# Graph convolution and mixture of experts on one core: all output combinations behind the last message pack, in units of two windows, with five routing groups in place of six

**Profiler page.** One profiled execution on the slowest core, in us unless ns is written; L12 is line 12 of the kernel. 1 busy time (PEld: TensorE's weight loads), 2 busy tenths in 40 slices (PEclk: granted clock), 3 DMA queues, 4 the chain that ended last, 5 costly groups with the idle time before them and its releaser, 6 DMA issues.

```text
span 1688.8 us, 25309 instructions
## 1 busy us (share of the span) xinstructions
PE 1267.3 (75%) x6960; PEld 1089.2 (64%) x6960; DVE 939.3 (56%) x3001; ACT 728.3 (43%) x1924; POOL 1100.9 (65%) x1123
## 2 busy tenths in 40 slices
PE   5797776776669973699983598986588885789892
PEld 2576665665558862588872477875477774678792
DVE  7779997676635562455553455554455554454233
ACT  5640002554546551366552355653355553542230
POOL 5227787776777637777767777776777777733113
PEclk9985556788889976899996599998699988898996
DMA  9355984449478614788753688863688855766574
GB/s 326 132 150 171 362 276 129 128 126 325 125 233 250 205 65 118 231 256 248 241 147 125 180 254 255 242 205 124 179 250 255 249 169 151 238 205 198 183 246 124
DMA packets 213013, 340.86 MB, mean 202 GB/s; under 512 B 37852, under 2 KB 140707, under 8 KB 211467
## 3 DMA queue, kind: packets, MB, share of 16 engines
q1 hardware_dynamic: 152715, 189.64, 33.9%
q0 software_dynamic: 52608, 142.00, 30.0%
q10 hardware_dynamic: 7552, 7.60, 1.5%
HBM read 263.69 MB, written 81.83 MB: 205 GB/s over the span
## 4 chain that ended last, share of the span: by engine, by line
PE 32%; POOL 22%; DVE 18%; issue 12%; ACT 10%; DMA 4%; ACTq 1%; DVEq 0%; SPq 0%; POOLq 0%
POOL ring L431 14%; PE ps L841 9%; PE ps L779 9%; PE ps L828 8%; ACT keep L931 6%; POOL slot_inputs L465 5%; DVE work L1163 4%; DVE work L1159 3%; PE ps L733 3%; DMA ring<-h_rows,recs 2%; POOL work L479 2%; ACT L956 2%; DVE work L1156 1%; POOL keep L421 1%; ACT work L956 1%
## 5 line engine op out<-in xcount | busy, mean ns | idle before, releaser
L431 POOL DMA_INDIRECT ring<-h_rows,recs x801 | 781.8, 976 | 249.3 <-issue 236.4
L931 ACT ACTIVATE keep<-lockb,coef 128x128 f32<-128x128 f32 x882 | 349.9, 480 | 313.0 <-DVE coef L1224 312.9
L779 PE MATMUL ps<-ring,S 128*128 128x256 f32 x1674 | 425.5, 413 | 24.5 <-DVE S L1231 24.5
L779 PEld LDWEIGHTS ps<-ring,S 128*128 128x128 f32 x1674 | 345.1, 209 | 83.0 <-DVE S L1231 28.1
L1231 DVE SCALAR_TENSOR_TENSOR S<-iota_row,coef,keep 128x128 f32<-128x128 f32 x882 | 293.3, 351 | 86.0 <-ACT keep L931 58.5
L828 PE MATMUL ps<-work,big 128*128 128x128 f32 x2240 | 288.4, 285 | 6.7 <-DMA big<-in_L_ffn_W_dram 5.7
L841 PE MATMUL ps<-big,work 128*128 x1120 | 270.9, 385 | 25.0 <-ACT work L956 23.4
L828 PEld LDWEIGHTS ps<-work,big 128*128 128x128 f32 x2240 | 276.5, 201 | 7.9 <-DMA big<-in_L_ffn_W_dram 6.3
L841 PEld LDWEIGHTS ps<-big,work 128*128 128x128 f32 x1120 | 204.6, 193 | 52.9 <-issue 30.4
L956 ACT ACTIVATE work<-ps,param_cols 128x128 f32<-128x128 f32 x560 | 158.0, 370 | 167.4 <-PE ps L828 166.0
L1333 DVE TENSOR_TENSOR work<-ps,b_b 128x256 f32<-128x256 f32 x140 | 59.4, 424 | 304.7 <-PE ps L841 299.2
(11 more groups left out here) (208 smaller groups left out, 1109.4 us busy)
## 6 DMA issues: line engine op xcount, KB each, us to landing
big<-in_L_ffn_W_dram SPq DMA_DIRECT2D x140, 512.0 KB, 4.8
big<-slot_inputs SPq DMA_DIRECT2D x140, 128.0 KB
slot_outputs<-work SPq DMA_DIRECT2D x140, 128.0 KB
ring<-h_rows,recs POOLq DMA_INDIRECT x801
slot_inputs<-zeros SPq DMA_DIRECT2D x2, 3456.0 KB, 29.0
h_rows<-ring SPq DMA_DIRECT2D x7, 899.5 KB, 5.2
xw<-x_rows SPq DMA_DIRECT2D x49, 128.0 KB
x_rows<-xw SPq DMA_DIRECT2D x49, 128.0 KB, 4.2
```

The lines of the kernel that those rows point to most:

```text
L431: g.indirect_dma_start(places[q][:, u, :], None, h_dram, bass.IndirectOffsetOnAxis(ap=idx[:, half * UN + u, 0:1], axis=0)).then_inc(gather ...
L779: pe.matmul(ps[:, w % 2, 0:D], S[:, t % NS, :], places[place_of[i]][:, u, 0:D], start=(c == 0), stop=(c == COLS - 1)).then_inc(messages_up, 1)
L931: act.activation(keep[:, i % 2, u, :], lockb[:, w % NLOCKB, :], ACT.Identity, scale=coef[:, i % 2, 5, u:u + 1], bias=coef[:, i % 2, 4, u:u ...
```

**Old kernel.**

- time, median of 3 runs: 1689.78 us (1688.43 to 1691.18)
- the profiled execution: its time, its span: 1690.58 us, 1688.8 us
- TensorE busy: 1267.3 us (75%)
- VectorE busy: 939.3 us (56%)
- ScalarE busy: 728.3 us (43%)
- GpSimd busy: 1100.9 us (65%)
- granted TensorE clock, mean: 0.852
- DMA: 340.86 MB, mean 202 GB/s

**Task.**

```python
# graph layer: 6250 nodes, 106250 edges sorted by dst, 256 features
h = x @ W_eff.T
msg = edge_weight[:, None] * h[src]
msg = jnp.where(mask0[:, None], 0.0, msg)
x2 = x + segment_sum(msg, dst, num_segments=n) + b
# mixture of experts: 8 experts, 256 -> 512 -> 256, top 2 of 8
top_vals, top_idx = jax.lax.top_k(logits, K)
w = jax.nn.softmax(top_vals, axis=-1)
for e in range(E):
    h = gelu(xn @ W1[e] + b1[e])
    y_e = h @ W2[e] + b2[e]
    y = y + y_e * w_full[..., e, None]
out = x2 + y
```

**Change tried.** Every output gather and combination now stands behind the last pack. The windows of a group are taken in units of two (26 units), each of them with one load of x2, four gathers, one turn of VectorE and one store; a slot takes at most two units. The first three units stand ahead of the last group's dispatch. Their buffers (three units deep) no longer lie in the work area but in the places of the ring that the last packs leave free; the work area gives the room to 24 instead of 16 normalised windows. The groups are 14, 12, 9, 7 and 7 windows instead of 6, 10, 10, 9, 8 and 6, which makes 133 expert tiles instead of 140. The expert weights of a group's first two tiles are asked for ahead of the wait for its dispatch. The lags and tile rates of the groups are set anew.

By the schedule's own arithmetic the groups' tiles stand in slots 35 to 53, 59 to 75, 77 to 90, 91 to 105 and 106 to 113 (before: 23 to 33, 38 to 52, 58 to 72, 76 to 89, 92 to 104 and 105 to 111), and the combinations in slots 99 to 111, 116 and 117.

```diff
-NREC, NLOCKB, NX, NXG, NXO, NXR, NW1 = 8, 4, 4, 16, 3, 4, 3
-GROUPS = (6, 10, 10, 9, 8, 6)
-SCATTER_LAGS = (15, 5, 5, 5, 5, 4)
-BEGIN_LAGS = (12, 7, 7, 7, 7, 6)
-FFN_RATES = (2, 2, 2, 2, 2.5, 3)
+NREC, NLOCKB, NX, NXG, NXO, NXR, NW1 = 8, 4, 4, 24, 3, 4, 3
+GROUPS = (14, 12, 9, 7, 7)
+SCATTER_LAGS = (6, 6, 6, 6, 4)
+BEGIN_LAGS = (8, 8, 8, 8, 6)
+FFN_RATES = (2, 2, 2, 2, 3)
+UNIT = 2
+UNITS_BESIDE = 2
...
+    for u, (w, n) in enumerate(units):
+        ready = last_pack[-1] + (2 if u < NXO else SCATTER_LAGS[-1] + 1)
+        at = max(ready, done_at[group_of[w]] + COMBINE_LAG, max(combine_in, default=0))
+        if len(combine_in.get(at, ())) == UNITS_BESIDE:
+            at += 1
+        combine_in.setdefault(at, []).append(u)
...
+                def gather_outputs(u):
+                    first, n = units[u]
+                    g_ = group_of[first]
+                    if u == 0:
+                        pool.wait_ge(messages_up, UN * (COMBINE_PACK + 1))
...
+                    if u >= NXO:
+                        pool.wait_ge(combined, u - NXO + 1)
+                    for a in range(n):
+                        w = first + a
+                        for k in range(2):
+                            g.indirect_dma_start(y_got[0:rows_of(w), u % NXO, a, k, :], None, ys_dram[g_],
+                                                 bass.IndirectOffsetOnAxis(ap=pos_i[0:rows_of(w), k, w:w + 1], axis=0)
+                                                 ).then_inc(y_got_in[u % NXO], 16)
...
                 def begin(g):
+                    load_w1(g, 0)
+                    load_w1(g, 1)
                     sp.wait_ge(sent[g % 2], sent_by(g))
                     for j in range(3):
                         load_rows(g, j)
-                    load_w1(g, 0)
-                    load_w1(g, 1)
...
+                def combine(u):
+                    first, n = units[u]
+                    dve.wait_ge(xo_in[u % NXO], 16 * (u // NXO + 1))
+                    dve.wait_ge(y_got_in[u % NXO], outputs_by[u])
+                    for k in range(2):
+                        for a in range(n):
+                            w, rows = first + a, rows_of(first + a)
+                            at = xo[0:rows, u % NXO, a, :]
+                            last = dve.scalar_tensor_tensor(at, y_got[0:rows, u % NXO, a, k, :], weight_k[0:rows, k, w:w + 1],
+                                                            at, ALU.mult, ALU.add)
```

More of the change, by code:

```diff
@@ L105, in gnn_moe_kernel @@
         done_at.append(slot - 1)
-    combine_at, at = [], 0
+    units = []
     for g in range(len(GROUPS)):
[L108 to L111, removed]
+        whole = [(w, min(UNIT, ends[g] - w)) for w in range(starts[g], ends[g], UNIT)]
+        if ends[g] == WINDOWS and whole[-1][1] > 1:
+            whole[-1:] = [(whole[-1][0], whole[-1][1] - 1), (WINDOWS - 1, 1)]
+        units += whole
     combine_in = {}
-    for w in range(WINDOWS):
-        combine_in.setdefault(combine_at[w], []).append(w)
+    for u, (w, n) in enumerate(units):
[4 more added lines that the diff above has]
+        combine_in.setdefault(at, []).append(u)
+    SLOTS = max(combine_in) + 1
+    outputs_by = [sum(2 * 16 * n for _, n in units[u % NXO:u + 1:NXO]) for u in range(len(units))]
     scatter_in = {last_pack[g] + SCATTER_LAGS[g]: g for g in range(len(GROUPS))}
@@ L187, in gnn_moe_kernel @@
             before_in.append(earlier[-1] if earlier else None)
+        COMBINE_PACK = PACKS - PERM + 1
+        o = place_of[COMBINE_PACK - 1] * PSIZE
+        assert place_of[COMBINE_PACK] == place_of[COMBINE_PACK - 1] + 1 and NXO * UNIT * 3 * D <= 2 * PSIZE
+        y_got = ring[:, o:o + NXO * UNIT * 2 * D].rearrange("p (s a k d) -> p s a k d", s=NXO, a=UNIT, k=2)
+        o += NXO * UNIT * 2 * D
+        xo = ring[:, o:o + NXO * UNIT * D].rearrange("p (s a d) -> p s a d", s=NXO, a=UNIT)
         w2_sb = big[:, 0:EXPERTS * HC * D]
@@ L219, in gnn_moe_kernel @@
         o += NXG * D
[L220 to L223, removed]
         hidT = work[:, o:o + 2 * H].rearrange("p (s k n) -> p s k n", s=2, k=HC)
@@ L467, in scatter @@
                                                  xg[0:rows, w % NXG, :], None).then_inc(sent[g_ % 2], 16)
-                def gather_outputs(w):
-                    g_ = group_of[w]
-                    if w == starts[g_]:
+                def gather_outputs(u):
[3 more added lines that the diff above has]
+                        pool.wait_ge(messages_up, UN * (COMBINE_PACK + 1))
+                    if first == starts[g_]:
                         done = first_tile[g_] + tiles_of[g_]
@@ L503, in _ @@
                         scatter(scatter_in[i])
-                    for w in combine_in.get(i, ()):
-                        gather_outputs(w)
+                    for u in combine_in.get(i, ()):
+                        gather_outputs(u)
             @block.sync
@@ L654, in load_spilled, with load_x2, store_out @@
                                  ).then_inc(reloaded[n], 16)
[L656 to L660, removed]
+                def load_x2(u):
+                    first, n = units[u]
+                    if u == 0:
+                        sp.wait_ge(messages_up, UN * (COMBINE_PACK + 1))
+                    for w in range(first, first + n):
+                        sp.wait_ge(x2_out[w % NX], 16 * (w // NX + 1))
+                    if u >= NXO:
+                        sp.wait_ge(out_out[u % NXO], 16 * (u // NXO))
+                    sp.dma_start(xo[:, u % NXO, 0:n, :],
+                                 x2_dram[first * P:(first + n) * P, :].rearrange("(a p) d -> p a d", p=P)
+                                 ).then_inc(xo_in[u % NXO], 16)
+                def store_out(u):
+                    first, n = units[u]
+                    sp.wait_ge(combined, u + 1)
+                    if first == WINDOWS - 1:
+                        sp.dma_start(out[first * P:N, :], xo[0:TAIL, u % NXO, 0, :]).then_inc(out_out[u % NXO], 16)
+                    else:
+                        sp.dma_start(out[first * P:(first + n) * P, :].rearrange("(a p) d -> p a d", p=P),
+                                     xo[:, u % NXO, 0:n, :]).then_inc(out_out[u % NXO], 16)
                 for i in range(SLOTS):
@@ L677, in _ @@
                                          ).then_inc(x2_out[(w - 1) % NX], 16)
-                    for w in combine_in.get(i, ()):
-                        if w == 0:
+                    for u in combine_in.get(i, ()):
+                        if u == 0:
                             load_x2(0)
-                        if w + 1 < WINDOWS:
-                            load_x2(w + 1)
+                        if u + 1 < len(units):
+                            load_x2(u + 1)
                     for g, j in steps.get(i, ()):
@@ L691, in _ @@
                             store_y(g, j - 2)
[L692 to L695, removed]
+                    for u in combine_in.get(i, ()):
+                        store_out(u)
                 for s in range(NXO):
-                    sp.wait_ge(out_out[s], 16 * len(range(s, WINDOWS, NXO)))
+                    sp.wait_ge(out_out[s], 16 * len(range(s, len(units), NXO)))
             @block.tensor
@@ L1335, in finish @@
                                       ).then_inc(y_down, 1)
[L1337 to L1345, removed]
+                def combine(u):
+                    first, n = units[u]
+                    dve.wait_ge(xo_in[u % NXO], 16 * (u // NXO + 1))
[6 more added lines that the diff above has]
+                                                            at, ALU.mult, ALU.add)
+                        if k == 0:
+                            c(last)
+                    last.then_inc(combined, 1)
                 coefs(0)
@@ L1369, in _ @@
                         sum_window(i // 2)
-                    for w in combine_in.get(i, ()):
-                        combine(w)
+                    for u in combine_in.get(i, ()):
+                        combine(u)
                     if i % 2 == 1 and i < PACKS:
```

**Predicted.** The prediction took GpSimd to bound the kernel up to the last pack and the experts' tiles on TensorE behind it. It summed 1689 - 105 + 45 = 1629 us, expected between 1598 and 1664 us.

**After the run.** The kernel now needs 3.1% less time.

The kernel took 1637.06 us (median of 4 runs, 1636.18 to 1639.49) against 1690.48 us for the kernel before in the same comparison: a ratio of 0.9687, 95% interval 0.9675 to 0.9699. That is 53 us less, and 8 us more than the predicted 1629 us.

What follows compares the result with a forecast made beforehand.

Steps and rivals of the forecast that it cites:

- 82 us for the gathers: Up to the last pack's messages: output gathers of 32 windows leave GpSimd, 64 operations at 1.28 us, saving 82 us.
- 25 of 48 us of waits for the routing: Up to the last pack: later, fewer dispatches give back some 25 of 48 us that GpSimd waits for VectorE's routing.
- The bound by TensorE's slots: Up to the last pack: two-tile slots cost TensorE 12.85 us; 56 such and 42 short ones come close to GpSimd's time.
- GpSimd sets the pace since it is never free: From 640 to 1500 us: GpSimd, busy 641 of 860 us in 670 operations of 1.28 us with gap, sets the pace.
- The tail, 45 us: Behind the last pack: combinations in line with tiles hold TensorE's output bank, 3.5 to 5 us in some eleven slots.
- The bandwidth estimate, 52 us of all DMA engines: Behind the last pack: 32 more windows move 16.8 MB, 52 us at 231 GB/s, beside weights already taking 0.71.
- The other side, 1730 us: Behind the last pack: 23 serial units of 8 us make the tail 300 us, ending at 1730 us; slower had chance 0.09.

**Why the prediction was right, and where it was off.**

The measured 1637 us lies within the forecast range of 1598 to 1664 us, and both of its halves came out near their forecasts: 98.6 us won ahead of the last pack (105 forecast), 47.3 us lost behind it (45 forecast).

**The main cause of the gain.** GpSimd, which issues one indirect DMA behind the other at 1.25 us each, set the pace for most of the stretch up to the last pack, and the change takes work and waiting off it there: 62 output gathers (77.5 us), two dispatch operations (2.6 us) and 23.5 us of its waits for the routing (37.3 us before, 13.8 after). With 12 us of smaller idle times its last message gather ended 115.8 us earlier. The last pack's messages ended 98.6 us earlier and not more, because TensorE's slots then set the pace, and they end 40.7 us behind the last gather in place of 23.5 us.

It's the two halves together that do it. With the combinations moved but the groups and lags of before, the kernel took 1684.3 us against 1690.9 us of before: the last pack ended only 43.3 us earlier, since GpSimd came to each dispatch too early and waited 69.3 us for the routing, and the part behind took 38 us more. With the new groups alone it took 1668.3 us, and the last pack ended 31.8 us earlier: no wait for the routing was left ahead of it, but the output gathers of the long first group waited 27.1 us for its tiles. With the change complete but the first four dispatches and their tiles one slot earlier, the waits rose from 13.8 to 42.5 us, the last pack ended 20.5 us later and the kernel took 1652.1 us.

**82 us for the gathers.** Right in kind and nearly in size; 64 operations at 1.28 us were counted, 62 at 1.25 us stand ahead of the last message gather. What the prediction did not say is that this term alone would have been halved: by itself the move gives 43.3 us.

**25 of 48 us of waits for the routing.** Right in size (23.5 us). Both reasons given, later and fewer dispatches, held: with the combinations moved the waits were 69.3 us with six groups, 42.5 us with five, and 13.8 us with five and a dispatch one slot later.

**The bound by TensorE's slots.** The prediction held that the first part couldn't fall much further, as TensorE's slots of 12.85 us come close to GpSimd's own time. That was right, and the bound was reached: the last pack's messages start 25.7 us behind those of the pack two ahead of it, 12.85 us a slot, where GpSimd needs 22.6 us for the gathers of two packs. VectorE, which starts each pack, waited 157.1 us for gathered rows before and 84.2 us after, and of these only 1 us behind 928 us. So of the 115.8 us that GpSimd gained, 17.2 us brought nothing. This is read from the two traces; no run takes still more work off GpSimd or off TensorE's slots to test it. (Of the 56 slots that the prediction counted with two tiles each, 53 hold a tile; the others only store outputs.) The statement that GpSimd sets the pace since it is never free was too strong for the kernel before as well: in stretches without output gathers, such as 720 to 840 us, no GpSimd operation is on that kernel's chain of waits.

**The tail, 45 us.** Right in size (47.3 us), but that is partly luck, as the mechanism was in part another. Forecast was that VectorE's combinations, in line with the tiles, hold up TensorE's single output bank, with the DMA engines loaded beside it, by 3.5 to 5 us in each of eleven slots. TensorE does idle 36.4 us more, but not evenly: 24.2 us is one gap ahead of the last group's first tile, where it had waited 6.3 us before, and the 18.6 us that are spread make 1.7 us for each of eleven slots. Another 9.6 us are no waiting at all: TensorE is busy longer with the same 834 instructions, at a mean granted clock of 0.81 in place of 0.87, for which the prediction had no term.

Single parts were taken out of the changed kernel. Leaving out 30.6 us of VectorE's arithmetic gave back 9.0 us of the tail and left the gap at 23.8 us. Halving the output gathers gave 19.8 us (by estimate 9 us of them are 7 gathers of the last windows at 1.25 us, which stand alone at the end), and halving the bytes of the first weights for the last two groups gave 8.1 us. The step that failed is the one that spread the price over all slots and left out the transfer queue that SyncE issues, in which the next group's first loads stand behind output stores that wait for the combinations. With those loads issued ahead of the last slot's stores the gap was 15.1 us and the kernel took 1629.4 us, 7.6 us less than the change. That this queue only waits is not the whole story either: with the x2 loads alone moved behind the tiles' loads the kernel took 1647.4 us, 10 us more, since VectorE then waited 24 us for x2.

**The bandwidth estimate, 52 us of all DMA engines.** It was no term of its own in the sum. The DMA share behind the last pack rose from 0.59 to 0.68, and to 0.87 from 1449 to 1509 us; but some 7 MB less behind the last pack (194 GB/s over 213 us in place of 218 over 223) gave 8 us, so bandwidth is a part of the loss, not its measure.

**The other side, 1730 us.** Units strictly one behind the other, 8 us each, didn't come about: GpSimd ran 44 gathers behind the dispatch with a single break of 1.6 us and waited 23.8 us in all for VectorE's combinations.

What stays open: the four costs in the tail overlap, their single gains (9, 20, 8 and 9 us off the tail) aren't a sum of parts, and how much would be left with all of them gone wasn't tried.

**What to carry to other kernels.**

Work taken off the engine that sets the pace only pays if that engine then finds nothing to wait for; look at the next wait in its own program order, here the dispatch behind the routing, and move that as well. It pays no further than to the time of the next engine: to see which one sets the pace, look at who waits for whom and not at who is never free. A move that gains little by itself (0.5% here) may be half of one that gains 3.1%. Where work is gathered at the end of a kernel, read the order in the queue that issues the transfers too: a load that could start early, placed behind a store that waits for other engines, starts late, and halving work elsewhere doesn't close its gap.

**What the runs showed of the hardware that wasn't expected.**

An indirect DMA of 128 rows of 1 KB costs GpSimd 0.95 us in the median (946 ns for message and for output gathers, in both kernels) and 0.30 us behind it, at a DMA share of 0.71 as at 0.87, where the single output gathers took 0.94 to 1.16 us. Not all cost the same: 36 gathers of another part of the messages, early in the kernel, took 1.22 us in the mean. The landing changes more. The message gathers landed in 3.1 us in the median in both kernels, the output gathers in 3.4 us before and in 4.2 us after, where they stand together behind the last pack. It doesn't follow the mean DMA share of the tail closely, though: it was 3.9 us at a share of 0.62, with half of the first weight matrix loaded for the last two groups, and 3.9 us too at 0.70, with most of the combinations' arithmetic left out.
